# Node stages of a four-layer graph kernel: three stages written as pipelines of batches, rows between stages kept on chip

## The chip, the cores and the metric

The kernel runs on one core of a Trainium2 chip. The metric is the device time of one execution in microseconds; the numbers given for a kernel are the median, the lowest and the highest of its runs. One further execution was recorded by the hardware profiler; all rows come from it.

## The reference

6,250 nodes with rows of 128 float32 numbers, 100,000 edges sorted by destination. Four graph layers follow one another, each with its own message, a reduction over the edges of a destination, an update of the node rows, a residual and a layer normalisation. In between:

```
# attention layers (two):  out = segment_sum(alpha * xl[src], dst) + x @ Wres.T + bias
x1 = layernorm(x + out)
# max layer:  msg = relu([x1[src], x1[dst], w] @ W1 + b1) @ W2 + b2;  agg = segment_max(msg, dst), 0 where no edge
x2 = layernorm(x1 + relu([x1, agg] @ U1 + c1) @ U2 + c2)
# equivariant layer:  s, v = x2[:, :32], x2[:, 32:] as 32 x 3;  s1, v1 = s @ W1_s, v @ W1_v
agg = segment_sum([m0, m1, m2, m3](s1[src], v1[src], edge), dst)        # 256 numbers a node
g = agg @ [W2_s, W2_v];  out = [silu(g_s) + s @ Ws_s, silu(g_gate) * g_v + v @ Ws_v]
x3 = layernorm(x2 + out)
# last layer, dinv = 1/sqrt(degree), 0 without edges
a = segment_sum(dinv[src] * dinv[dst] * x3[src], dst);  out = leaky_relu((share * (x3 + b)) + (a * x3) @ W.T, 0.01)
x4 = layernorm(x3 + out)
```

The code block gives the mathematics in short; constants such as 1/sqrt(32) and the factor of silu are left out.

## The kernel before

The nodes are padded to 49 windows of 128 rows. A **node stage** treats the windows in 7 batches of 7 (`BATCH`, `NBATCH`); a **sweep** treats the edges in 208 groups of 4 tiles of 128 edges, and leaves running sums per tile in a slab in HBM. The order of the whole is written out in `graph_layers`: attention nodes and sweep twice, `max_nodes` (names `mn_`), max sweep (`ms_`), `update_nodes` (`un_`), equivariant sweep (`es_`), `equi_nodes` (`en_`), last sweep (`ns_`), `norm_nodes` (`nn_`). Each stage is a block of its own: all engines end it before the next begins.

In a sweep POOL fetches the source rows by indirect DMAs (`gather_rows`, L504) into a ring of 8 groups, PE multiplies one-hot matrices with them, DVE accumulates, SP stores the slab. In a node stage `load_last` (L522 to L528) reads, for each window, the number of its last tile into a register and issues one DMA for that tile's slab row block: on SP, or on SP and POOL (4 and 3 windows) in `max_nodes`.

The order of work on each engine is written out by hand. `run_batches` takes a list of (lag, function): in step s it calls each function for batch s - lag. Engines wait for each other through semaphores; a `Chain` (`step`) makes an engine wait for its own last instruction.

- `max_nodes` normalises with `layer_moments` on DVE (batch-norm statistics, L1052) and `newton_root` on POOL (15 operations on 7 columns, L1066); ACT applies scale and shift. PE's `bases` (L1272 to L1281) forms for each window three products into one bank: the residual weight times hT, the identity times x, the identity times the scaled own row.
- The other three stages normalise with `normalise` (L1016): DVE subtracts the mean, squares, reduces, ACT takes a square root, DVE multiplies.
- `update_nodes`: aggregate on DVE (L1626), x1 and agg turned by PE, hidden product (L1712), relu, update (L1725), residual and normalisation (L1643), then the products s1, v1 and skip (L1704). x2, sv and skip go to HBM. All loads and stores are issued by SP.
- `equi_nodes`: agg turned, product with WB (L2120), DVE masks it (L2075), ACT takes silu (L2102), DVE gates, adds x2 + skip (added by POOL, L2026), normalises, stores x3 and the scaled rows xd.
- `norm_nodes`: agg times x3 turned and multiplied (L2334), POOL forms share * (x3 + b) (L2273, L2275), DVE adds, scales, takes the leaky maximum, the residual and the normalisation.

`hT` is a tensor on chip, 49 windows wide, which `max_nodes` fills with the turned x1 and the max sweep reads.

## Time and profile before

| | us |
|---|---|
| median of 3 runs | 6282.59 (6281.14 to 6285.74) |
| profiled execution | 6292.49 |
| its span, first to last instruction | 6290.8 |
| busy: PE, DVE, POOL, ACT | 4594.9, 4286.6, 4131.8, 2602.2 |
| granted PE clock, mean | 0.863 |
| HBM read, written | 611.32 MB, 384.11 MB |

The busy times are means over stages with different limits. A timeline row gives the start in us from the span's start, the duration in us, the engine, the line, the operation, what it writes and reads, the shape, how many instructions are merged (x7), and in brackets how long the engine was idle before and what ended that. SPq, ACTq and PEq are the sequencers of these engines. The granted clock is a share of 2.4 GHz: 1 is that, 0.5 is 1.2 GHz.

### The profile page before, as it was taken

How to read it: one execution, taken by the hardware profiler on the slowest of the kernel's cores; microseconds unless marked ns; L12 is line 12 of the kernel's file. 1: busy time of each engine (PE TensorE's matmuls, PEld its weight loads, DVE VectorE, ACT ScalarE, POOL GpSimd, SP SyncE). 2: the span in 40 equal slices, each digit the busy share in tenths (PEclk: the TensorE clock that was granted, in tenths of full speed). 3: DMA queues.
4: the chain of work that ended last, by engine and by line, in shares of the span. 5: the costliest groups of instructions: out<-in, count | busy, mean ns of one | idle time of the engine just before them, and what ended most of it. 6: DMA issues, size and time to landing. Idle time of an engine off the chain costs nothing. (4 is left out here: it accounts for less than half of the span.)

```text
span 6290.8 us, 136761 instructions
## 1 busy us (share of the span) xinstructions
PE 4594.9 (73%) x28125; PEld 3725.1 (59%) x28125; DVE 4286.6 (68%) x15387; ACT 2602.2 (41%) x7258; POOL 4131.8 (66%) x4384
## 2 busy tenths in 40 slices
PE   1788888868888887699998966999999634444442
PEld 0677777757777776577777744766666533333332
DVE  5477777766777776499989964877777654444447
ACT  0266666625666665322222224888888510000000
POOL 1377777736777775577777722777777447777772
PEclk9799999989999999799999987999999855555555
DMA  4487787856788887599999943555555545555553
GB/s 120 132 190 184 182 184 185 183 148 161 182 182 185 183 183 173 146 216 222 211 210 210 212 112 92 158 155 152 153 154 151 151 110 105 106 105 105 106 105 79
DMA packets 1366145, 988.45 MB, mean 157 GB/s; under 512 B 177190, under 2 KB 1296488, under 8 KB 1365782
## 3 DMA queue, kind: packets, MB, share of 16 engines
q1 hardware_dynamic: 805013, 468.73, 29.4%
q0 software_dynamic: 136704, 283.01, 21.1%
q10 hardware_dynamic: 424272, 235.07, 15.1%
q14 instruction: 112, 0.91, 0.0%
q8 instruction: 44, 0.72, 0.0%
HBM read 611.32 MB, written 384.11 MB: 158 GB/s over the span
## 5 line engine op out<-in xcount | busy, mean ns | idle before, releaser
L504 POOL DMA_INDIRECT as_rows<-xl,src x1664 | 1587.4, 954 | 652.4 <-issue 505.4
L504 POOL DMA_INDIRECT es_rows<-sv,src x832 | 816.4, 981 | 253.5 <-issue 252.3
L504 POOL DMA_INDIRECT ms_rows<-ha,src x832 | 796.4, 957 | 272.3 <-issue 251.5
L504 POOL DMA_INDIRECT ns_rows<-xd,src x832 | 787.6, 947 | 284.0 <-issue 253.2
L909 PE MATMUL as_banks<-ident,as_rows 128*128 128x128 f32 x3328 | 679.6, 286 | 312.8 <-DMA as_rows<-xl,src 300.2
L2168 PE MATMUL ns_total<-ns_rows,ns_pick 128*128 128x129 f32 x1664 | 430.0, 439 | 643.4 <-DMA ns_rows<-xd,src 640.7
L2168 PEld LDWEIGHTS ns_total<-ns_rows,ns_pick 128*128 128x128 f32 x1664 | 372.7, 329 | 700.7 <-DVE ns_pick L2180 462.7
L909 PEld LDWEIGHTS as_banks<-ident,as_rows 128*128 128x128 f32 x3328 | 509.7, 193 | 377.5 <-issue 366.2
L2180 DVE TENSOR_SCALAR ns_pick<-iota_f,dstrel 128x128 f32<-128x128 f32 x832 | 263.5, 318 | 573.1 <-PE ns_total L2168 573.1
L910 PE MATMUL as_banks<-as_hot_t,as_xr 128*128 128x128 f32 x3328 | 650.4, 277 | 0.0
L970 DVE SCALAR_TENSOR_TENSOR as_leaky<-as_banks,as_leaky 128x512 f32<-128x512 f32 x416 | 287.6, 691 | 474.0 <-ACT as_leaky L848 423.5
L1011 DVE SCALAR_TENSOR_TENSOR as_acc<-as_acc,as_rescale,as_banks 128x129 f32<-128x129 f32 x1664 | 579.1, 348 | 15.1 <-PE as_banks L930 10.5
L848 ACT ACTIVATE as_leaky<-as_banks 128x512 f32<-128x512 f32 x416 | 248.4, 597 | 808.0 <-PE as_banks L910 788.9
L930 PEld LDWEIGHTS as_banks<-as_rows,as_weight 128*128 128x128 f32 x3328 | 438.0, 192 | 209.3 <-issue 199.7
L1966 DVE SCALAR_TENSOR_TENSOR es_acc<-es_acc,same,es_total 128x256 f32<-128x256 f32 x832 | 395.5, 475 | 212.6 <-PE es_total L1910 211.7
L866 ACT ACTIVATE as_weight_t<-as_masked,as_minus_max 128x128 f32<-128x128 f32 x1664 | 527.7, 396 | 0.0
L910 PEld LDWEIGHTS as_banks<-as_hot_t,as_xr 128*128 128x128 f32 x3328 | 511.9, 194 | 0.0
L1088 ACT ACTIVATE nn_prod_inT<-nn_turned 128x512 f32<-128x512 f32 x7 | 4.2, 598 | 1113.1 <-PE nn_turned L1082 1113.1
L930 PE MATMUL as_banks<-as_rows,as_weight 128*128 128x129 f32 x3328 | 441.6, 275 | 10.9 <-DVE as_acc L1011 10.9
L916 PE MATMUL as_banks<-as_leaky,as_att_all 128*128 128x512 f32 x832 | 426.7, 594 | 0.0
L978 DVE CUSTOM_DVE_ANT_0 as_masked<-as_banks,as_masked 128x128 f32<-128x128 f32 x1664 | 384.4, 287 | 60.0 <-PE as_banks L916 54.6
L1399 ACT ACTIVATE ms_hidden<-ms_banks 128x512 f32<-128x512 f32 x208 | 124.2, 597 | 667.8 <-PE ms_banks L1435 585.9
(355 smaller groups left out, 10874.1 us busy)
## 6 DMA issues: line engine op xcount, KB each, us to landing
slab_att<-as_acc ACTq DMA_DIRECT2D x416, 260.0 KB
as_xr<-xr SPq DMA_DIRECT2D x1664, 64.0 KB
slab_equi<-es_acc SPq DMA_DIRECT2D x208, 512.0 KB
slab_max<-ms_acc ACTq DMA_DIRECT2D x208, 258.0 KB
slab_norm<-ns_acc SPq DMA_DIRECT2D x208, 258.0 KB
as_dst_row<-dst_rows SPq DMA_DIRECT2D x416, 128.0 KB
ms_hb<-hb SPq DMA_DIRECT2D x832, 64.0 KB
as_rows<-xl,src POOLq DMA_INDIRECT x1664
```

The source lines that it names most:

```text
L504: pool.indirect_dma_start(out=rows[:, q, j, 0:width], out_offset=None, in_=table, in_offset=bass.IndirectOffsetOnAxis(ap=t.src[:, n:n + 1] ...
L866: last = act.activation(weight_t[:, q % 2, j, :], masked[:, q % 2, j, :], ACT.Exp, bias=minus_max[:, q % 4, j:j + 1])
L909: pe.matmul(out, rows[:, q, j, 0:D], t.ident[:, :], start=True, stop=False, skip_group_check=True)
L910: last = pe.matmul(out, xr[:, q % 4, j, :], hot_t[:, q % 4, j, :], start=False, stop=True, skip_group_check=True)
L916: pe.matmul(score[:, q % 2].rearrange("p j e -> p (j e)"), att_all[:, :], leaky[:, q % 2, :], start=True, stop=True).then_inc(s_score, 1)
L930: last = pe.matmul(total[:, j // 2, (j % 2) * C:(j % 2 + 1) * C], weight[:, q % 2, j, :], rows[:, q, j, :], start=True, stop=True)
L970: dve.scalar_tensor_tensor(out=leaky[:, q % 2, :], in0=z[:, q % 2, :], scalar=0.2, in1=leaky[:, q % 2, :], op0=ALU.mult, op1=ALU.add).then ...
L978: last = dve.tensor_tensor_reduce(masked[:, q % 2, j, :], score[:, q % 2, j, :], masked[:, q % 2, j, :], 1.0, -BIG, ALU.add, ALU.max, tile ...
L1011: dve.scalar_tensor_tensor(out=acc[:, q % 4, j, 0:C], in0=before, scalar=rescale[:, q % 4, j:j + 1], in1=total[:, j // 2, (j % 2) * C:(j % ...
L1966: dve.scalar_tensor_tensor(out=acc[:, q % 4, j, :], in0=before, scalar=t.same[:, bass.ds(g * GROUP + j, 1)], in1=total[:, j, :], op0=ALU.m ...
L2168: last = pe.matmul(total[:, q % 2, j // 2, (j % 2) * C:(j % 2 + 1) * C], pick[:, q % 2, j, :], rows[:, q, j, :], start=True, stop=True)
L2180: dve.tensor_scalar(pick[:, q % 2, j, :], t.iota_f[:, :], t.dstrel[:, bass.ds(g * GROUP + j, 1)], None, ALU.is_equal).then_inc(s_pick, 1)
```

## The change

Names: `mn_x` is x in `max_nodes` as read by PE's identity product, and x1 as turned; `un_x` is x1 before, x2 after.

- `max_nodes`: x and the own rows have semaphores of their own. `bases` (x by identity over 512 and 384 columns, then the weight product) runs one step earlier; a new function `own_rows` adds the scaled rows, by identity over 512 and 384 columns.
- `update_nodes`: hT stands in for the turned x1; the skip rows, now x2 times (Ws + I), are written over hT; x2 is not stored. Slab loads are shared by SP and POOL, weights are loaded by ACT's queue. Normalisation as in `max_nodes`. Degrees' roots are taken once at the end.
- `equi_nodes`: skip and x2 loads and the x3 store go; x3 is written over hT. Windows without edges read a slab of zeros (`last_equi`), so the masking on DVE goes. Two accumulators of products; normalisation as in `max_nodes`; no square root on ACT.
- `norm_sweep` adds the bias to x3 for all windows ahead of its loop (`x3b`).
- `norm_nodes`: ACT multiplies x3b by the share, PE adds it by identity products, ACT forms 0.01 times the sum, DVE takes the maximum; x3 comes from hT.
- `prepare_schedule`: the table `last_equi` and the zero slab.

PE in `max_nodes`, before, a step in the middle (`mn_prod` and `mn_turned` are products and turning of older batches):

```order
L1269 MATMUL mn_prod<-mn_W,hT 128x128 x7
L1082 MATMUL mn_turned<-ident,mn_x 128x128 x7
L1278 MATMUL mn_base<-att_wt,hT 128x128
L1279 MATMUL mn_base<-mn_x,ident 128x128
L1280 MATMUL mn_base<-mn_scaled,ident 128x128
L1278 MATMUL mn_base<-att_wt,hT 128x128
L1279 MATMUL mn_base<-mn_x,ident 128x128
L1280 MATMUL mn_base<-mn_scaled,ident 128x128
```

and after:

```order
L1246 MATMUL mn_base<-mn_x,ident 128x512
L1246 MATMUL mn_base<-mn_x,ident 128x384
L1249 MATMUL mn_base<-att_wt,hT 128x128 x7
L1238 MATMUL mn_prod<-mn_W,hT 128x128 x7
L1256 MATMUL mn_base<-mn_scaled,ident 128x512
L1256 MATMUL mn_base<-mn_scaled,ident 128x384
L1050 MATMUL mn_turned<-ident,mn_x 128x128 x7
```

The product with the scaled rows stands alone behind the wait for them; x and the weight product of the next batch stand ahead of `mn_prod`.

PE in `update_nodes`, before, one step:

```order
L1082 MATMUL un_left<-ident,un_x 128x128 x7
L1082 MATMUL un_left<-ident,un_agg 128x128 x7
L1704 MATMUL un_right<-un_WP,un_yT 128x256 x7
L1712 MATMUL un_right<-un_inT,un_U 128x512 x2
L1712 MATMUL un_right<-un_inT,un_U 128x384 x2
L1725 MATMUL un_right<-un_U,un_hidT 128x128 x7
L1082 MATMUL un_left<-ident,un_y 128x128 x7
```

and after:

```order
L1699 MATMUL un_hid<-hT,un_U 128x512
L1700 MATMUL un_hid<-un_aggT,un_U 128x512
L1699 MATMUL un_hid<-hT,un_U 128x384
L1700 MATMUL un_hid<-un_aggT,un_U 128x384
L1710 MATMUL un_prod<-un_WP,un_yT 128x256 x7
L1050 MATMUL un_turned<-ident,un_agg 128x128 x7
L1718 MATMUL un_upd<-un_U,un_hidT 128x128 x7
L1050 MATMUL un_turned<-ident,un_x 128x128 x7
```

The turning of x1 is gone, agg is turned a batch ahead, and the last turning waits for a batch that ACT has normalised.

ACT in `equi_nodes`, before, one batch:

```order
L2102 ACT_TABLE_LOAD
L2102 ACTIVATE en_gates<-en_G 128x448
L2104 ACT_TABLE_LOAD
L2104 ACTIVATE en_stats<-en_stats 128x7
L1088 ACTIVATE en_accT<-en_turned 128x512
L1089 ACTIVATE en_accT<-en_turned 128x384
```

and after:

```order
L2068 ACTIVATE en_accT<-en_turned 128x512
L2068 ACTIVATE en_accT<-en_turned 128x384
L2076 ACTIVATE en_gates<-en_prod 128x192 x2
L2076 ACTIVATE en_gates<-en_prod 128x64
L2068 ACTIVATE en_accT<-en_turned 128x512
L2068 ACTIVATE en_accT<-en_turned 128x384
L2085 ACTIVATE hT<-en_y,en_norm 128x128 x7
```

The table loads and the square root are gone; seven normalising rows of an older batch are added.

The diff, cut to its core:

```diff
@@ max_nodes, PE
                 def bases(b):
                     p = b % 2
-                    pe.wait_ge(s_scaled, b + 1)
-                    wait(pe, s_y, b - 1)
-                    for w in range(BATCH):
-                        out = base[:, p, w // 4, (w % 4) * P:(w % 4 + 1) * P]
-                        pe.matmul(out, t.hT[:, b * BATCH + w, :], t.att_wt[1][:, 2, :], start=True, stop=False, skip_group_check=True)
-                        pe.matmul(out, t.ident[:, :], x[:, b % 3, w, :], start=False, stop=False, skip_group_check=True)
-                        last = pe.matmul(out, t.ident[:, :], scaled[:, b % 2, w, :], start=False, stop=True, skip_group_check=True)
+                    pe.wait_ge(s_rows[b % 3], 16 * (b // 3 + 1))
+                    wait(pe, s_y, b - 1)
+                    for c, n in ((0, 4), (1, 3)):
+                        pe.matmul(base[:, p, c, 0:n * P], t.ident[:, :], x[:, b % 3, 4 * c:4 * c + n, :].rearrange("p w n -> p (w n)"),
+                                  start=True, stop=False, skip_group_check=True)
...
+                def own_rows(b):
+                    pe.wait_ge(s_scaled, b + 1)
...
-                run_batches([(4, products), (3, turn), (1, bases)])
+                run_batches([(0, bases), (4, products), (1, own_rows), (3, turn)])
@@ update_nodes
@@ POOL
+                run_batches([(0, slabs), (3, roots)])
+                pool.wait_ge(s_deg, 1)
+                newton_root(pool, step, deg_norm[:, :, :], has[:, :], s_dinv)
...
@@ SP
+                run_batches([(4, out), (0, slabs), (1, rows)])
...
@@ ACT
+                run_batches([(1, hidden), (3, taken), (2, normalised), (0, agg_t), (2, x2_t)])
-                run_batches([(0, inputs), (2, products), (0, hidden), (1, root)])
...
@@ DVE
+                aggregate(0)
+                aggregate(1)
+                scale_weights()
+                for b in range(NBATCH):
+                    residual(b)
+                    if b + 2 < NBATCH:
+                        aggregate(b + 2)
...
@@ PE
+                def turn_out(b):
+                    pe.wait_ge(s_x2, b + 1)
+                    wait(pe, s_aggt, min(b + 3, NBATCH))
+                    wait(pe, s_yt, b)
+                    turn_batch(pe, t, turned, x2[:, b % 2]).then_inc(s_turn2, 1)
@@ equi_nodes
@@ ACT
+                for b in range(NBATCH + 2):
+                    if b < NBATCH:
+                        copies(b, 0)
+                    if 1 <= b <= NBATCH:
+                        gate(b - 1)
+                    if b < NBATCH:
+                        copies(b, 1)
+                    if b >= 2:
+                        normalised(b - 2)
...
@@ DVE
+                run_batches([(0, sums), (1, scaled)])
@@ norm_sweep, DVE
+                dve.wait_ge(s_bias, 16)
+                for b in range(NBATCH):
+                    windows = slice(b * BATCH, (b + 1) * BATCH)
+                    dve.tensor_tensor(t.x3b[:, windows, :], t.hT[:, windows, :], bcast_mid(bias[:, :], BATCH), ALU.add)
@@ norm_nodes
@@ ACT
+                run_batches([(0, shares), (1, slopes), (0, copies), (2, normalised)])
@@ PE
+                def products(b):
+                    pe.wait_ge(s_scaled, b + 1)
+                    wait(pe, s_leaky, b - 1)
+                    pe.matmul(prod[:, p, 0, :], t.ident[:, :], scaled[:, p, 0:4, :].rearrange("p w n -> p (w n)"),
+                              start=True, stop=False, skip_group_check=True)
...
+                    pe.wait_ge(s_pt, b + 1)
```

## Rows read from the trace of the kernel before

**Rows 1.** Page, part 5: line, engine, op; busy us, mean ns; idle us, releaser
```profile
L504 POOL DMA_INDIRECT ns_rows<-xd,src x832 | 787.6, 947 | 284.0 <-issue 253.2
```

**Rows 2.** Stretches: PE, PEld, DVE, ACT, POOL busy us; PEclk, DMA share, GB/s
```profile
2491.00:2606.00 115.00, 64.59 (x441) 62.66 (x441) 40.65 (x226) 48.09 (x133) 34.33 (x126) 0.74 0.51 142
3681.00:3878.00 197.00, 99.23 (x399) 67.23 (x399) 93.02 (x176) 48.88 (x120) 15.26 (x8) 0.74 0.31 84
4965.00:5110.00 145.00, 58.38 (x294) 54.95 (x294) 86.97 (x149) 34.92 (x55) 15.39 (x8) 0.68 0.49 134
5110.00:6161.00 1051.00, 429.99 (x1664) 372.67 (x1664) 457.34 (x1665) 0.00 (x0) 787.65 (x832) 0.50 0.50 105
6161.00:6291.00 130.00, 35.94 (x148) 31.09 (x148) 102.09 (x134) 8.33 (x21) 32.00 (x14) 0.53 0.29 76
```

**Rows 3.** Timeline, DVE, max nodes: start us, us, instruction [idle before, releaser]
```profile
2511.70 1.90 DVE L1212 SCALAR_TENSOR_TENSOR mn_y<-mn_acc,mn_own,mn_base 128x128 f32<-128x128 f32 x7 [2.11 <-PE mn_base L1280]
...
2532.82 1.90 DVE L1212 SCALAR_TENSOR_TENSOR mn_y<-mn_acc,mn_own,mn_base 128x128 f32<-128x128 f32 x7 [3.93 <-PE mn_base L1280]
...
2578.55 1.90 DVE L1212 SCALAR_TENSOR_TENSOR mn_y<-mn_acc,mn_own,mn_base 128x128 f32<-128x128 f32 x7 [11.09 <-PE mn_base L1280]
```

**Rows 4.** Timeline, POOL and DVE, update
```profile
3699.35 2.07 POOL L1576 TENSOR_TENSOR un_y<-un_x,un_c_row 128x896 f32<-128x896 f32 x1 [17.51 <-DMA un_x<-x]
...
3699.51 1.94 DVE L1633 TENSOR_SCALAR un_has<-un_deg 128x7 f32<-128x7 f32 x1
...
3715.52 0.69 DVE L1647 TENSOR_TENSOR un_y<-un_y,un_right 128x512 f32<-128x512 f32 x1 [0.63 <-PE un_right L1725]
...
3855.46 0.69 DVE L1647 TENSOR_TENSOR un_y<-un_y,un_right 128x512 f32<-128x512 f32 x1
```

**Rows 5.** Timeline, DVE, equivariant nodes
```profile
4997.52 0.39 DVE L2080 TENSOR_SCALAR en_gates<-en_gates 128x448 f32<-128x448 f32 x1 [3.60 <-ACT en_gates L2102]
...
5093.35 0.39 DVE L2080 TENSOR_SCALAR en_gates<-en_gates 128x448 f32<-128x448 f32 x1 [0.71 <-ACT en_gates L2102]
```

**Rows 6.** Timeline, DVE and POOL, last node stage
```profile
6180.68 2.98 POOL L2273 TENSOR_TENSOR nn_r<-nn_x,nn_bias 128x896 f32<-128x896 f32 x1 [2.22 <-DMA nn_x<-x]
...
6183.61 0.68 DVE L2298 TENSOR_TENSOR nn_r<-nn_r,nn_prod 128x512 f32<-128x512 f32 x1
...
6273.55 0.69 DVE L2298 TENSOR_TENSOR nn_r<-nn_r,nn_prod 128x512 f32<-128x512 f32 x1
```

**Rows 7.** Timeline, PE, max nodes and update
```profile
2532.62 1.73 PE L1269 MATMUL mn_prod<-mn_W,hT 128*128 128x128 f32 x14
...
2545.75 3.33 PE L1269 MATMUL mn_prod<-mn_W,hT 128*128 128x128 f32 x14 [5.95 <-ACT mn_ha L1089]
...
3709.07 3.27 PE L1712 MATMUL un_right<-un_inT,un_U 128*128 128x512 f32 x8 [1.94 <-ACT un_inT L1089]
...
3867.32 5.69 PE L1704 MATMUL un_right<-un_WP,un_yT 128*128 128x256 f32 x14 [1.07 <-ACT un_yT L1089]
```

**Rows 8.** Timeline, ACT, max nodes
```profile
2531.62 2.14 ACT L1226 ACTIVATE mn_scaled<-mn_own_row,mn_own 128x128 f32<-128x128 f32 x7
...
2535.14 0.60 ACT L1088 ACTIVATE hT<-mn_turned 128x512 f32<-128x512 f32 x1 [1.28 <-PE mn_turned L1082]
...
2541.95 2.80 ACT L1245 ACTIVATE mn_x<-mn_y,mn_norm 128x128 f32<-128x128 f32 x7 [5.83 <-POOL mn_norm L1076]
```

**Rows 9.** Timeline, POOL, max nodes
```profile
2530.72 1.71 POOL L528 DMA_DIRECT2D mn_acc<-slab_att  x3 [1.84 <-issue]
2537.52 0.25 POOL L1069 TENSOR_SCALAR mn_norm<-mn_norm 128x7 f32<-128x7 f32 x1 [5.10 <-DVE mn_norm L1063]
```

**Rows 10.** Timeline, SP and DVE, start of max nodes
```profile
2493.65 1.89 SPq L528 DMA_DIRECT2D mn_acc<-slab_att  x4
...
2498.72 0.17 DVE L541 TENSOR_TENSOR mn_part<-mn_acc,ceiling 128x7 f32<-128x7 f32 x1 [11.18 <-DMA mn_acc<-slab_att]
```

**Rows 11.** Timeline, PE, start of the last sweep
```profile
5117.33 2.09 PE L2168 MATMUL ns_total<-ns_rows,ns_pick 128*128 128x129 f32 x8 [35.27 <-DMA ns_rows<-xd,src]
```

More of the change, by code:

```diff
@@ L1122, in max_nodes @@
         s_in = [sem(f"s_in{p}") for p in range(3)]
+        s_rows = [sem(f"s_rows{p}") for p in range(3)]
         s_dve = sem("s_dve")
@@ L1707, in hidden @@
[L1707 to L1719 removed]
+                    wait(pe, s_yt, b - 2)
@@ L2091, in _ @@
[L2091 to L2105 removed]
+                    z = t.hT[:, b * BATCH:(b + 1) * BATCH, :]
@@ L2127, in norm_sweep @@
+                for b in range(NBATCH + 1):
+                    if b < NBATCH:
+                        turn(b, 0)
+                    if b >= 1:
+                        products(b - 1, (0, 1))
+                    if b < NBATCH:
+                        turn(b, 1)
+                    if b >= 1:
+                        products(b - 1, (2,))
+def norm_sweep(nc, t, W1_b):
     groups = TILES // GROUP
@@ new lines, in outputs @@
+                    wait(dve, s_x4, b - 1)
+                    for w in range(BATCH):
+                        n = b * BATCH + w
+                        last = dve.scalar_tensor_tensor(out=y[:, p, w, :], in0=leaky[:, w, :], scalar=t.dinv_sb[:, n:n + 1], in1=t.hT[:, n, :],
+                                                        op0=ALU.mult, op1=ALU.add)
+                    step(last)
+                    layer_moments(dve, step, y[:, p], stats[:, p], moments[:, p], norm[:, p], s_moments)
+                inputs(0)
@@ L2310, in _, with shares @@
+                for b in range(NBATCH):
+                    if b + 1 < NBATCH:
+                        inputs(b + 1)
+                    outputs(b)
             @block.scalar
             def _(act):
+                def shares(b):
+                    act.wait_ge(s_slab[b % 4], 16 * 4 * (b // 4 + 1))
+                    act.wait_ge(s_slab_rest[b % 4], 16 * (BATCH - 4) * (b // 4 + 1))
+                    wait(act, s_prod, b - 1)
+                    for w in range(BATCH):
+                        last = act.activation(scaled[:, b % 2, w, :], t.x3b[:, b * BATCH + w, :], ACT.Copy, scale=acc[:, b % 4, w, D:C])
+                    last.then_inc(s_scaled, 1)
@@ L2338, in graph_layers @@
+                for b in range(NBATCH):
+                    if b + 1 < NBATCH:
+                        turn(b + 1)
+                    products(b)
 def graph_layers(nc, a, out):
```

703 lines of the change are left out of this document (360 added, 343 removed).

## The prediction

> **What bounds the kernel now.** I read the page's 40 slices first, then the view by stretches: four node stages (one core, 7 batches of 7 windows each) lie between long sweeps over edge tiles. The sweeps are paced by POOL's gathers, 0.947 us each with 0.3 us of issue between them (253.2 over 831) [rows 1], and no instruction inside a sweep's loop changes. So the time must come from the four node stages [rows 2]: 115 + 197 + 145 + 130 = 587 us. In none of them is an engine busy throughout (the highest: DVE 102 of 130 in the last): they are chains. Next the timelines of these stages, engine by engine, for the time from one batch to the next and for what lies ahead of the first and behind the last. What repeats:
> - max nodes (already a pipeline): y begins at 2511.7 and, six batches later, 2578.6: 11.1 us a batch [rows 3];
> - update: 3715.5 to 3855.5 at the residual, 23.3 us a batch; 34 ahead, 23 behind [rows 4];
> - equivariant: 4997.5 to 5093.4 at the gates, 16.0; 32.5 ahead, 17 behind [rows 5];
> - last: 6183.6 to 6273.6 at the first sum, 15.0; 22.6 ahead, 17 behind [rows 6].
>
> **Durations I use.** PE: 14 records (seven float32 products of 128 columns) 1.73 us at the high clock, so 0.22 to 0.25 a product, and 3.33 at the low one; seven transposes are half of that; the hidden layer's eight records of 512 and 384 columns 3.27; the fourteen of 256 columns 5.69 at the low clock, some 4.3 when they follow other work (ACT takes them no faster) [rows 7]. ACT: seven normalising rows 2.80, seven scaled rows 2.14, 512 columns copied 0.60, so a batch 1.1 [rows 8]. DVE: 512 columns 0.69, so 896 about 1.1; y to the end of the moments 4.7, 1.9 of it y [rows 3, 4, 9]. POOL: a root chain of 15 small operations from 2537.5 to the normalising at 2541.9, 4.4; three slab loads with their register loads 1.84 + 1.71 [rows 8, 9]. SP: four slab loads 1.9 from 2493.65, their data used at 2498.7; with register loads and the first issue ahead of them a stage's first slabs are usable after 7 us, and 3.2 after the last issue [rows 10].
>
> **Identity products over 512 columns, max nodes.** Joining columns saves almost nothing: 7 products of 128 take 1.6 to 1.7 us, and the 896 columns at the hidden layer's rate (3.27 for 2 x 896) 1.6. What helps is the order: x and the weight product now stand before the wait for the scaled rows. Loop over two batches: normalise 2.8, take 1.5, scale 2.15, base, y and moments 4.7, root 4.4. The base fell from 4.7 (21 products) to 1.5, or 3 at the low clock, which PE has after its idle 5.95 us [rows 7]. From 11.1 to about 9.6 a batch: -9, and -1 at the start. Term: **-10** (bounds -3, if POOL and ACT keep the pace, and -18).
>
> **Update.** Gone: the x1 transposes and copies (hT already holds them), x2 and skip through HBM, DVE's centring passes, the square roots. Step, from PE's hidden product at 0: hidden 3.3; ACT's relu until 4.4; products of batch b-2 with ACT taking them until 7.5; ACT normalises b-1 until 10.3, copies agg until 11.4; PE turns x2 until 12.4. The new wait of that turn is on ACT's copy of agg(b+1); behind it on PE stands the next hidden product. Root loop: update ends at 9.2, residual and moments 5.1, root 4.4, so norm(b-1) is there at 19 minus a step, plus 1 to 2 us of held POOL (below): 12.5 to 13.5 a step; I take **13**. Slab loop: SP stores sv before it loads, so taken(b-2) to aggregate(b+2) is 0.4 + 3 + 1.9 + 3.2 + 2.8 = 11.3 us; it fits. Start: slabs usable at 7 to 8 instead of 17.8 us, since weights go through ACT's queue: hidden(0) at 3695. The first two steps take 20 together, then 4 x 13: hidden(6) at 3767. Behind it: 8.5 to the update, 5.1, 4.4, 2.8, turn and copy 2.8, last products 5.7 at the low clock, store and hand-over 5: 3802 instead of 3878.5. Term: **-77** (-55 at 16.5 a step, -90 at 11).
>
> **Equivariant.** Gone: two table loads a batch, skip and x2 loads, x3's store, centring. Loop over two batches: gates, sums and moments 5.5, root 4.4, normalise 2.8, then copies and products to the next gates 3.5: 16.2, or 8.1 a batch; POOL's own work is 4.4 + 3.6 = 8.0. With held roots and a part of PE's work at the low clock (28 records 6.7 against 3.5) I take **9.3**. Start: slabs at 8 instead of 17.7, gates at 22: 4987; 6 x 9.3; behind it 5.5 + 4.4 + 2.8 + 1.4 + 6 = 20: 5063 instead of 5110. Term: **-47** (-25 at 13, -55 at 8).
>
> **Last.** POOL's two 896-column passes go (up to 2.98 each), ACT gets 7 scaled rows and two slope passes, 7.1 us a batch in all. PE's turn, identity and products are 8.0 us at the low clock (0.53 there now [rows 2]) and stand between ACT's two copies: 1.1 + 8.0 + 1.1 = 10.2; at the high clock the root loop gives 8.6 to 9.4. I take **10**. First leaky value after 24 us, six steps less the missing turn 58, then 1.9 + 2.7 + 4.4 + 2.8 + 6 = 18: 100 instead of 129. Term: **-29** (-15 at 12.3, -38 at 8.6).
>
> **Added elsewhere.** Three DVE operations and a 128 KB store in the preparation: +1. Seven 896-column adds ahead of the last sweep: 7.6 us plus the bias load, while PE gets the first rows only 7 us in [rows 11]; picks come about 5 us later. Behind them wait PE and the gather of group 8, which is issued 40 us in; DVE's 457 us are spread over 208 groups, 2.2 of the 5.0 us of each, PE's 2.1, so they catch up [rows 2]: 0 (bounds 0 and +8; the upper one is the cover gone). Fewer HBM tables: 0 (bounds -10 and +10, 0.2% of the sweeps).
>
> **Sum.** -10 - 77 - 47 - 29 + 1 = -162 us. The profiled execution took 6292.5 (span 6290.8, 1.7 around it), so 6130.5; it lies 9.9 above the median of 6282.6, so I forecast **6121**.
>
> **A rule against the change.** Where POOL's 2.07 us pass ran, a 7-element DVE operation took 1.94, and POOL's pass 2.98 instead of 2.07 beside a DVE one [rows 4, 6]: they hold each other up. So each small root operation can stand behind a DVE pass of 1.1; in update and last, two or three such passes fall into a chain: +2 us. I took half of that.
> The Trainium skill (SBUF — State Buffer, "Who interferes with whom") says the pair of ports is an exclusive lock, taken by a DVE instruction with two SBUF inputs against a GpSimd instruction that reads SBUF. By that rule, the waits above are this lock, and every aggregate and every last sum in the new stages meets the root chains; that is rival B.
>
> **Rivals.**
> A. The forecast: steps 13, 9.3, 10, 9.6. Chance 0.62; its own range 6095 to 6148.
> B. Roots held, or late slabs: each step 2.5 us longer in the three rewritten stages, 18 x 2.5 = 45 us less: 6166. For: the 1.94 above; against: in max nodes the same root chain takes 4.4 with DVE busy at its side. Chance 0.17.
> C. PE stays at the high clock since it rests less, and loops close at 11.5, 8, 8.5, 9: 9 + 8 + 9 + 4 = 30 us more: 6091. For: the 1.73 us in the dense part of max nodes [rows 7]; against: means of 0.53 to 0.74 in the four stages [rows 2]. Chance 0.17.
> D. Slower than before: gathers. The tables lie elsewhere in HBM. 4,160 gathers at +0.04 us would cost 166 us and eat the gain; from there on it is slower, at +0.05 about 6330. Against: the issue, not the landing, paces them. Chance 0.03.
> That the change doesn't do what it says: if only traffic fell and the chains stayed, only heads go (-10 each): 6250. Chance 0.01.
>
> **Numbers.** 0.2% is about what a measurement of this kernel can tell. Range 6080 to 6175 (A, most of B and C). Faster 0.96, same 0.01, slower 0.03.
>
> **What would show it.** Right: steps of 13, 9.3, 10 and 9.6 us between batches; stages of about 120, 98, 100 and 105 us; no table load in the equivariant stage; gathers still 0.95 us. Wrong: a step over 15 in update (which wait ends it: POOL's norm or the slabs?); root chains over 6 us; a sweep that grew by over 10 us, above all the last one's start.

## The result, and the profile after

The changed kernel took 6137.65 us (median of 4 runs, 6129.97 to 6138.6), the kernel before 6282.85 (4 runs on the same chip): ratio 0.9766, 95% interval 0.9749 to 0.9783, so 145 us or 2.3% faster. In a second set of 5 runs the ratio was 0.9768 (0.9753 to 0.9782). The forecast was 6121 in a range of 6080 to 6175.

The stages, in us: a node stage is read from its first instruction, a sweep from its first gather. Of both kernels a second trace was taken, and the last column but one has the lengths of the stage in all traces of the changed order in which nothing of it was edited:

| part | before | before, 2nd trace | after | after, 2nd trace | all unedited, changed kernel | forecast |
|---|---|---|---|---|---|---|
| up to the max nodes | 2491.7 | 2480.5 | 2488.1 | 2489.2 | 2481.8 to 2491.5 | |
| max nodes | 114.8 | 113.0 | 110.3 | 110.3 | 106.1 to 110.3 | 104.8 |
| max sweep | 1075.0 | 1077.4 | 1074.4 | 1077.6 | | |
| update | 197.7 | 194.0 | 121.2 | 121.2 | 120.9 to 129.9 | 120.7 |
| equivariant sweep | 1085.9 | 1082.2 | 1086.4 | 1085.7 | | |
| equivariant nodes | 145.8 | 144.7 | 90.3 | 90.1 | 89.5 to 93.3 | 98.8 |
| last sweep | 1050.9 | 1052.1 | 1053.2 | 1053.7 | 1052.3 to 1054.9 | 1050.9 |
| last nodes | 129.0 | 129.0 | 112.4 | 112.9 | 110.1 to 112.9 | 100.0 |

The first pair of spans differs by 154.5 us (6290.8 and 6136.3), the second by 132.3 (6273.0 and 6140.7); the mean, 143.4, is close to the 145 of the medians. A single trace can lie 10 us beside its kernel's median, and the parts before the first changed stage alone scatter by 11.

The view by stretches of the kernel after, one row for each node stage and the last sweep, beside [rows 2] (PE, PEld, DVE, ACT, POOL busy us; granted clock, DMA share, GB/s):

```profile
2488.00:2598.00 110.00, 64.57 (x301) 48.10 (x301) 40.95 (x226) 47.76 (x133) 34.28 (x126) 0.79 0.54 148
3673.00:3794.00 121.00, 78.90 (x350) 56.83 (x350) 51.80 (x174) 55.91 (x147) 47.80 (x145) 0.84 0.32 84
4880.00:4970.00 90.00, 45.68 (x294) 42.02 (x294) 41.57 (x170) 37.52 (x98) 42.04 (x127) 0.78 0.42 109
4971.00:6023.00 1052.00, 429.92 (x1664) 372.66 (x1664) 465.55 (x1671) 0.00 (x0) 790.02 (x832) 0.50 0.50 105
6024.00:6136.00 112.00, 41.18 (x176) 29.85 (x176) 46.87 (x190) 46.34 (x126) 38.27 (x126) 0.68 0.22 59
```

VectorE's work fell by 41, 45 and 55 us in the update, equivariant and last stages (in [rows 2]: 93.02, 86.97, 102.09), ScalarE's and the pool's (GpSimd, POOL in the rows) rose there, and the granted clock rose in all four (from 0.74, 0.74, 0.68, 0.53). Still no engine is busy throughout. The page's row for the gathers, beside [rows 1]: they have not slowed down in the mean.

```profile
L507 POOL DMA_INDIRECT ns_rows<-xd,src x832 | 790.3, 950 | 263.3 <-issue 253.2
```

The steps from batch to batch, as [rows 3] to [rows 6] show them for the kernel before (VectorE's timeline; the equivariant stage at ScalarE's last gates of the first and the last batch):

```profile
2508.91 1.90 DVE L1181 SCALAR_TENSOR_TENSOR mn_y<-mn_acc,mn_own,mn_base 128x128 f32<-128x128 f32 x7 [2.87 <-PE mn_base L1256]
...
2569.12 1.90 DVE L1181 SCALAR_TENSOR_TENSOR mn_y<-mn_acc,mn_own,mn_base 128x128 f32<-128x128 f32 x7 [6.93 <-PE mn_base L1256]
...
3693.10 0.69 DVE L1657 TENSOR_TENSOR un_y<-un_x,un_upd 128x512 f32<-128x512 f32 x1 [6.52 <-PE un_upd L1718]
...
3768.20 0.69 DVE L1657 TENSOR_TENSOR un_y<-un_x,un_upd 128x512 f32<-128x512 f32 x1 [5.79 <-PE un_upd L1718]
...
4899.94 0.23 ACT L2076 ACTIVATE en_gates<-en_prod 128x64 f32<-128x64 f32 x1 [0.98 <-PE en_prod L2151]
...
4950.14 0.23 ACT L2076 ACTIVATE en_gates<-en_prod 128x64 f32<-128x64 f32 x1 [0.21 <-PE en_prod L2151]
...
6042.61 0.69 DVE L2344 TENSOR_TENSOR nn_leaky<-nn_small,nn_prod 128x512 f32<-128x512 f32 x1 [7.72 <-ACT nn_small L2388]
...
6117.54 0.69 DVE L2344 TENSOR_TENSOR nn_leaky<-nn_small,nn_prod 128x512 f32<-128x512 f32 x1
```

A sixth of each difference: 10.0 us a batch in the max nodes (11.1 before), 12.5 in update (23.3), 8.4 in equivariant (16.0), 12.5 in the last stage (15.0).

### The profile page after: what moved, and what is told of

The parts are those of the page before. It is cut to its first block and busy times, and to the rows that moved or that the text cites. A ratio compares the mean times of both kernels' runs of the same rounds, so it can differ in the third digit from the quotient of the medians.

```text
span 6136.3 us, 137016 instructions
## 1 busy us (share of the span) xinstructions
PE 4566.6 (74%) x27964; PEld 3686.4 (60%) x27964; DVE 4155.8 (68%) x15471; ACT 2649.5 (43%) x7433; POOL 4201.2 (68%) x4750
## 5 line engine op out<-in xcount | busy, mean ns | idle before, releaser
L2368 ACT ACTIVATE nn_scaled<-x3b,nn_acc 128x128 f32<-128x128 f32 x49 | 15.1, 398 | 1066.5 <-DMA nn_acc<-slab_norm 1066.5
## 6 DMA issues: line engine op xcount, KB each, us to landing
as_dst_row<-dst_rows SPq DMA_DIRECT2D x416, 128.0 KB
```

## The experiments

Every experiment is the changed kernel with the edit shown. Where no ratio is given there was one execution, and it is read by its stages. Stages that an edit doesn't touch give further samples of the unedited stage; they are the last column but one of the table.

**The last stage: TensorE's order.** The stage was to run at 10 us a batch and took 12.5, in truth 13.7 to 14.1, since its last step has no next batch and takes 5.7. One step of it, from the timelines of VectorE, TensorE, ScalarE and VectorE again, in order of time:

```profile
6056.74 0.69 DVE L2344 TENSOR_TENSOR nn_leaky<-nn_small,nn_prod 128x512 f32<-128x512 f32 x1 [7.28 <-ACT nn_small L2388]
...
6062.50 1.09 DVE L2338 TENSOR_TENSOR nn_prod_in<-nn_acc,hT 128x896 f32<-128x896 f32 x1
...
6063.65 1.76 PE L1050 MATMUL nn_turned<-ident,nn_prod_in 128*128 128x128 f32 x7 [8.03 <-DVE nn_prod_in L2338]
6065.20 1.91 PE L2407 MATMUL nn_prod<-nn_scaled,ident 128*128 128x512 f32 x2
6066.90 1.05 PE L2409 MATMUL nn_prod<-nn_scaled,ident 128*128 128x384 f32 x2
6067.79 1.72 PE L2413 MATMUL nn_prod<-nn_WT,nn_prod_inT 128*128 128x128 f32 x14
...
6069.55 0.60 ACT L2387 ACTIVATE nn_small<-nn_prod 128x512 f32<-128x512 f32 x1 [7.34 <-PE nn_prod L2413]
...
6070.63 0.69 DVE L2344 TENSOR_TENSOR nn_leaky<-nn_small,nn_prod 128x512 f32<-128x512 f32 x1 [7.04 <-ACT nn_small L2388]
```

The rows close a circle over one batch. VectorE forms leaky, y and moments (5.76 us from 6056.74), then the product inputs of the next batch (1.1). TensorE has waited 8.03 us for these, since turn(b+1) stands ahead of products(b) in its order. The turn, identity products and products take 5.9, the slopes 1.1: 13.9 us. The work of batch b thus waits for the end of batch b-1.

```
 for b in range(NBATCH):
+    products(b)
     if b + 1 < NBATCH:
         turn(b + 1)
-    products(b)
```

> The changed kernel with one edit in the last node stage: TensorE's order is products(b) and then turn(b+1), where it was turn(b+1) and then products(b). Theory L (a loop over one batch): after the change the stage runs at 12.5 us a batch because VectorE's inputs(b+1) stand behind the moments of batch b-1, TensorE's turn(b+1) waits for them and products(b) stand behind that turn. With the products first they are done while VectorE is still at batch b-1, and the step is what VectorE has to do in a batch, near 7 us of work plus its waits for the roots: 8 to 9 us. The stage goes from 112.4 us to 84 to 92, the time from 6137.7 to about 6112. Rival P (the pool's roots, 5.8 us, and ScalarE's passes behind them set the step): the step stays at 12 to 12.5 us and the stage within 3 us of 112. Rival C (TensorE falls to its low clock, granted 0.68 in this stage, and its turns, products and identities at low clock take 4.7 us and more a batch): the step falls to 10 to 11 us only, the stage to 98 to 104.

Measured: ratio 0.9728 (0.9712 to 0.9744), last stage 81.9 us, 30.5 less than 112.4, step 8.3. VectorE's timeline now:

```profile
6057.02 0.69 DVE L2344 TENSOR_TENSOR nn_leaky<-nn_small,nn_prod 128x512 f32<-128x512 f32 x1 [1.63 <-ACT nn_small L2388]
...
6065.77 0.69 DVE L2344 TENSOR_TENSOR nn_leaky<-nn_small,nn_prod 128x512 f32<-128x512 f32 x1 [1.89 <-ACT nn_small L2388]
```

Theory L holds; the stage gave even more than its 84 to 92, and neither rival's price fits. Two lines in another order are worth almost twice what the rewriting of this stage had brought.

**Two Newton steps in place of three**, in all four stages.

```
-    for _ in range(3):
+    for _ in range(2):
```

> The changed kernel with two Newton steps in place of three in every root of the four node stages: each chain on the pool is four instructions shorter (14 become 10), about 1.3 us of 4.4 and 1.7 us of 5.9. It leaves a part of the computation out and shows how far each stage's step hangs on that chain. If the chain is inside a loop over two batches (theory T), a step falls by half of it, 0.7 to 0.8 us: update stage 121.2 to about 116, equivariant stage 90.3 to about 87, max nodes 110.3 to 108 or 110. If the chain is in a loop over one batch, a step falls by 1.3 to 1.7 us and a stage by 9 to 12. If it is beside the loop (theory N, my reading for the last stage, where VectorE, TensorE and ScalarE's slopes make the loop), only the one chain at the stage's end shows: 1.3 to 2 us, last stage 112.4 to about 110.5.

Measured: last stage 109.3 us with the step still 13.7: the root is beside its loop, as theory N says. Equivariant 83.8 (90.3): gates 7.2 us apart in the mean in place of 8.4. The means hide that the first and the last step are short in both kernels; the four in the middle fell from 9.2 to 7.8. The pool's timeline in the equivariant stage of this run says what sets them:

```profile
4904.56 0.20 POOL L1044 TENSOR_TENSOR en_norm<-en_norm 128x7 f32<-128x7 f32 x1
4906.59 1.71 POOL L532 DMA_DIRECT2D en_acc<-slab_equi  x3 [1.83 <-issue]
4908.32 0.53 POOL L1037 TENSOR_SCALAR en_norm<-en_norm 128x7 f32<-128x7 f32 x1
```

A root ends, 1.83 us of index reads and 1.71 of slab issues follow, and the next root starts at once and takes 4.3: 7.8 us, the step. In the changed kernel the same three parts follow each other without a wait in the same place, with roots of 5.2 to 6.0 us there. So the pool's own work paces the middle of this stage, and neither of the two loops through the root that the expectation priced. (A chain has 15 instructions and 11 in this run, not 14 and 10.)

Update 120.6 (120.9 to 129.9 unedited) and max nodes 105.5 (106.1 to 110.3): just below their scatter, and in update less than the 5 us of theory T.

**ScalarE finishes a batch before the next**, in update and equivariant, with skip rows on chip, wide products and the single table kept.

```
 # update
-run_batches([(1, hidden), (3, taken), (2, normalised), (0, agg_t), (2, x2_t)])
+run_batches([(1, hidden), (3, taken), (1, normalised), (0, agg_t), (2, x2_t)])
 # equivariant
-if b >= 2:
-    normalised(b - 2)
+if b >= 1:
+    normalised(b - 1)
```

> The changed kernel with one thing undone in the update and in the equivariant stage: ScalarE's normalised(b) stands one step earlier in its order, right behind gate(b) or hidden(b) and ahead of the next batch's work, as in a kernel that finishes a batch before the next; everything else stays (skip rows on chip, wide products, no table load). Theory P (the gain of both stages is the overlap of the batches): ScalarE then stands for moments and root in every step. Equivariant stage: 5.0 of sums and moments, 5.0 to 5.8 of root, 2.8 of normalising, 2.2 of copies and 2 of gates, 17 to 19 us a step in place of 8.4, and the stage goes from 90.3 us to 135 to 155, where it was 145.8 before. Update stage: 1.1 + 1.8 + 5.5 + 5.8 + 2.8 + 2.2 and TensorE's hidden products, 19 to 23 us a step in place of 12.5, and the stage from 120.5 or 122 to 160 to 185, where it was 197.7. Rival Q (the gain came from what no longer goes through memory and from fewer and wider instructions): the steps grow by 3 us at most, and the stages to 110 and 140 at most.

Measured: 6269.75 us, within 0.1% of the kernel before (6267.26 beside it). Equivariant 136.6 us with a step of 16.7, update 206.8 us with 27.2 in the middle. The view of waits of this kernel in its update stage (us in total, times, longest):

```profile
ACT un_x L1618 <- POOL un_norm L1044: 87.2, 7, 13.1
```

ScalarE now waits for every root. The steps are longer than those of the kernel before (23.3 and 16.0), so theory P holds for them: the overlap of the batches is what made them short, and without it the two stages together are back at their old time (343.4 us, before 343.5). But that sum hides a second, smaller gain, which this edit leaves in place: the start. From the first instruction to the first residual of the update stage, and to the first gates of the equivariant one, the kernel before took 34.0 and 32.5 us, the changed one 20.3 and 19.5, and this run 21.1 and 19.9. So some 13 us of the gain of each stage come from what stands ahead of the first batch, where weights go through ScalarE's queue, two engines load the slabs and some rows are not loaded any more; which of these gives how much was not tried. My price for update was too low (19 to 23 us a step): TensorE's turn waits for the late normalising too, and its hidden products stand behind that turn.

**The last sweep's start.** Forecast was no change; it took 2.3 us more. The second trace of the kernel before has 1052.1, the lowest of the changed order 1052.3, so the length alone settles nothing; the rows do. The 801st gather is issued 1001.1 us after the first in the kernel before, and 1003.8 and 1004.2 in the two traces of the changed one. The pool's timeline at the sweep's start in the changed kernel, with VectorE's row of the seven additions (4972.98 to 4980.08):

```profile
4972.11 0.96 POOL L507 DMA_INDIRECT ns_rows<-xd,src  x1 [0.30 <-issue]
4973.38 1.51 POOL L507 DMA_INDIRECT ns_rows<-xd,src  x1 [0.30 <-issue]
4975.19 1.70 POOL L507 DMA_INDIRECT ns_rows<-xd,src  x1 [0.30 <-issue]
...
4979.20 1.70 POOL L507 DMA_INDIRECT ns_rows<-xd,src  x1 [0.30 <-issue]
...
4972.98 7.10 DVE L2239 TENSOR_TENSOR x3b<-hT,ns_bias 128x896 f32<-128x896 f32 x7 [2.70 <-DMA ns_bias<-in_L_gnn_W_b_dram]
```

The gathers issued beside the additions take 1.51 to 1.70 us, the one before them 0.96. The edit puts the bias into a PSUM bank, so that each addition has one operand in SBUF:

```
+pe.matmul(bias_bank[:, 0:D], t.ident[:, :], bias[:, :], start=True, stop=True).then_inc(s_bank, 1)
-dve.tensor_tensor(t.x3b[:, windows, :], t.hT[:, windows, :], bcast_mid(bias[:, :], BATCH), ALU.add)
+dve.tensor_tensor(t.x3b[:, windows, :], t.hT[:, windows, :], bcast_mid(bias_bank[:, 0:D], BATCH), ALU.add)
```

> The changed kernel with one edit at the start of the last sweep: the seven additions of the bias to the rows (x3b) read the bias from a PSUM bank, into which one identity product has put it, and so have one SBUF operand in place of two. Theory H (VectorE's pass with two SBUF operands holds the pool's issue of gathers): beside these additions the gathers took 1.51 to 1.70 us in place of 0.95; with one operand in PSUM they take 0.95 to 1.0, and the sweep falls from 1053.2 us back to 1050.5 to 1051.5. Rival D (the gathers at the start of a block are slow for their own reason, or any VectorE pass of 1 us holds them): they stay at 1.5 us and more while the additions run, and the sweep stays at 1053.

Measured: sweep 1051.6 us. The pool's rows and VectorE's, of that run:

```profile
4971.64 0.94 POOL L507 DMA_INDIRECT ns_rows<-xd,src  x1 [0.30 <-issue]
4972.89 0.94 POOL L507 DMA_INDIRECT ns_rows<-xd,src  x1 [0.30 <-issue]
...
4967.07 7.07 DVE L2244 TENSOR_TENSOR x3b<-hT,ns_bias_bank 128x896 f32<-128x896 f32 x7 [3.53 <-PE ns_bias_bank L2211]
```

VectorE adds as long as before (7.07 us), and the gathers beside it take 0.94 to 0.95. Theory H holds: not a VectorE pass as such, but one with two SBUF operands holds up the issue of a gather. The two runs that carried this edit on have 1050.0 and 1049.6 us, and in the three runs with the edit the 801st gather comes 1000.3 to 1002.2 us after the first.

**The max nodes.** Here 10 us were forecast and 4.5 came (3.6 between the means of two traces each; 5.7 against the mean of the six unedited ones, 108.2). One step of the changed kernel, from the timelines of TensorE and ScalarE, in order of time:

```profile
2545.96 1.77 PE L1256 MATMUL mn_base<-mn_scaled,ident 128*128 128x512 f32 x4 [0.85 <-ACT mn_scaled L1195]
2547.57 0.93 PE L1050 MATMUL mn_turned<-ident,mn_x 128*128 128x128 f32 x7
...
2548.53 0.60 ACT L1056 ACTIVATE hT<-mn_turned 128x512 f32<-128x512 f32 x1 [2.52 <-PE mn_turned L1050]
...
2553.57 2.15 ACT L1195 ACTIVATE mn_scaled<-mn_own_row,mn_own 128x128 f32<-128x128 f32 x7 [0.52 <-ACT mn_ha L1057]
...
2555.77 1.77 PE L1256 MATMUL mn_base<-mn_scaled,ident 128*128 128x512 f32 x4 [0.58 <-ACT mn_scaled L1195]
```

This too is a circle over one batch: own_rows, the turn, then on ScalarE copies, normalised, taken and the next scale, on which own_rows wait again, 9.8 us. ScalarE does not wait for the pool's root in it; in six traces of this order it does so only for the first batch. The loop over two batches of the prediction is therefore not the one that closes here. Three orders and one width were tried. First TensorE:

```
-run_batches([(0, bases), (4, products), (1, own_rows), (3, turn)])
+run_batches([(1, own_rows), (0, bases), (4, products), (3, turn)])
```

> The changed kernel with one edit in the max node stage: TensorE's order in a step is own_rows(s-1), bases(s), products(s-4), turn(s-3), where it was bases(s), products(s-4), own_rows(s-1), turn(s-3). Theory O (order): own_rows, on which the y rows wait, stand behind bases of the next batch at the start (6.4 us for two of them at low clock) and behind products, which wait for ScalarE's copy, later on (idle 4.69 us ahead of mn_prod). With own_rows first the head of the stage falls by about 3 us and the step from 10.0 to about 9.3, the stage from 110.3 us to 100 to 104. Rival S (ScalarE): a step is ScalarE's work, 47.8 us over seven batches with its waits for turns, and what moves ahead on TensorE comes back as a wait of the copies: the stage stays within 2 us of 110.3. It tells also why the stage gave 4.5 us where 10 were forecast.

Measured: 133.2 us, and neither theory had that. TensorE's timeline of that run:

```profile
2547.76 3.35 PE L1256 MATMUL mn_base<-mn_scaled,ident 128*128 128x512 f32 x4 [7.34 <-ACT mn_scaled L1195]
2550.91 2.73 PE L1246 MATMUL mn_base<-mn_x,ident 128*128 128x512 f32 x4
2553.48 1.72 PE L1249 MATMUL mn_base<-att_wt,hT 128*128 128x128 f32 x14
2555.04 1.73 PE L1238 MATMUL mn_prod<-mn_W,hT 128*128 128x128 f32 x14
2556.60 0.93 PE L1050 MATMUL mn_turned<-ident,mn_x 128*128 128x128 f32 x7
2564.80 2.07 PE L1256 MATMUL mn_base<-mn_scaled,ident 128*128 128x512 f32 x2 [7.27 <-ACT mn_scaled L1195]
```

All of bases and products now stand between own_rows and the turn, ScalarE's copies wait for the turn, and the next scale, on which own_rows wait, stands behind these copies: the same circle, now of 17.0 us. In the kernel as it is, bases and products are done ahead of the wait. The second order takes the turn out of the circle and so breaks it:

```
-run_batches([(0, bases), (4, products), (1, own_rows), (3, turn)])
+run_batches([(3, turn), (0, bases), (4, products), (1, own_rows)])
```

> The changed kernel with one edit in the max node stage: TensorE's order in a step is turn(s-3), bases(s), products(s-4), own_rows(s-1), where turn(s-3) stood last. With own_rows first the stage had grown to 133.2 us. Theory A (ScalarE stands while TensorE does own_rows and the turn): in a step ScalarE does scale and exps, and then its copies wait for a turn that TensorE issues behind own_rows, which wait for that scale (idle 2.52 us ahead of each copy, 4.36 to 5.00 where TensorE is at low clock). The turn needs nothing of this step, so at the head of TensorE's row it is done before ScalarE comes to the copies: a step falls from 9.8 to 11.5 us (10.0 in the mean) to what ScalarE or TensorE work in it, 6.8 to 8.5 us, and the stage, 105.5 to 110.3 us in four runs of the same order, to 92 to 101. Rival B (the roots on the pool, or the loads of slabs and rows, 3.00 and 1.79 us of wait seen ahead of bases): the step stays above 9.5 us and the stage above 103.

Measured: 104.9 us, the step 10.0 in the mean, 8.4 and 13.4 by turns: theory A falls. ScalarE now waits for the root (1.11 to 6.40 us ahead of its normalised rows) in place of the turn. With the circle gone, the loop over two batches of the prediction closes, at the same 10.0. ScalarE's taken is a part of both:

```
-run_batches([(1, scale), (0, exps), (3, copies), (2, normalised), (4, taken)])
+run_batches([(1, scale), (0, exps), (4, taken), (3, copies), (2, normalised)])
```

> The changed kernel with one edit in the max node stage: ScalarE's order in a step is scale(s-1), exps(s), taken(s-4), copies(s-3), normalised(s-2), where taken(s-4) stood last. With the turn first on TensorE the step stayed at 10.0 us in the mean, and ScalarE then waited for the roots (2.21 to 6.40 us). Theory R (a loop over two batches through the root sets the step: sums and moments 4.6, root 4.4 to 4.9, normalising 2.8, taken and its issue 1.6, scale 2.15, own_rows 1.67 to 3.3, y again): taken out of it gives 0.8 us a step, and the stage falls from 105.5 to 110.3 us to 100 to 104. Rival C (TensorE's low clock, which a shorter step doesn't lift): the stage stays at 105 to 110.

Measured: 99.4 us, and 99.9 in the last run below, which has the edit too; the step 9.3. This is 6.7 us below the lowest unedited trace, a little under the range of theory R. TensorE's order is again the old one here, so it is first of all the circle over one batch that got shorter: the taking now stands in the time in which ScalarE waited for the turn. It is out of the loop over two batches as well, and the run doesn't tell how much of the gain each of the two gives. The time of this run, 6138.99 us, shows nothing of the 8 us, since its update stage took 128.0.

The last of the four takes the joining back:

```
-for c, n in ((0, 4), (1, 3)):
-    pe.matmul(base[:, p, c, 0:n * P], t.ident[:, :], x[:, b % 3, 4 * c:4 * c + n, :]...)
+for w in range(BATCH):
+    pe.matmul(base[:, p, w // 4, (w % 4) * P:(w % 4 + 1) * P], t.ident[:, :], x[:, b % 3, w, :]...)
 # and own_rows in the same way
```

> The changed kernel with one part undone in the max node stage: the identity products (of x and of the scaled rows) are again seven of 128 columns each in place of one of 512 and one of 384. Theory E (as forecast: columns count, not instructions): TensorE's busy time for them is the same within 0.2 us a batch (1.67 us for a batch of either at high clock) and the stage stays in the range of 105.5 to 110.3 us that four runs of the same order show. Rival J (joining saves the weight load and a gap at each product): each batch of narrow products takes 0.3 us and more longer, the step grows by 0.6 us and more and the stage to 112 to 116, near the 114.8 of the kernel before.

In this run the node rows come out wrong, for a reason that no run shows, so it is read for its times alone. Measured: 108.8 us, inside the unedited range. Its identity products, beside the wide ones of the changed kernel:

```profile
2505.75 1.73 PE L1256 MATMUL mn_base<-mn_scaled,ident 128*128 128x128 f32 x14
```

```profile
2507.20 1.67 PE L1256 MATMUL mn_base<-mn_scaled,ident 128*128 128x512 f32 x4
```

1.73 us in 14 records against 1.67 in 4: 0.06 a batch. Theory E, joining is worth nothing; rival J falls.

**Both kernels once more.**

> The kernel before once more, for a second trace of it: four runs of the changed order showed the max node stage at 105.5 to 110.3 us and the update stage at 120.5 to 127.2, without an edit in either. If the stages of the kernel before scatter as much, its 114.8 us of the max node stage may be 109 to 120 in another run, and the gain of 4.5 us of that stage isn't told from none. If they don't scatter, the four stages come out within 1 us of 114.8, 197.7, 145.8 and 129.0.

> The changed kernel once more, on the chip of the run beside it, for its ratio there (0.9766, 0.9749 to 0.9783, so far) and a second trace. Its stages are expected where the unedited stages of the other runs lay: max nodes 105.5 to 110.3 us, update 120.6 to 127.9, equivariant 89.5 to 92.6, last 110.1 to 112.4.

Their stages are in the table. The kernel before scatters by 0 to 4 us a stage. The gain of the max nodes is small, but both its traces (113.0 and 114.8) lie above all six of the changed order.

**Putting it together.** Three edits: the two that had helped, and in the last stage

```
-run_batches([(0, shares), (1, slopes), (0, copies), (2, normalised)])
+run_batches([(1, slopes), (0, shares), (0, copies), (2, normalised)])
```

> The changed kernel with three edits together: the last node stage with TensorE's products(b) ahead of turn(b+1), as measured (81.9 us in place of 112.4, a step of 8.26 us); the bias in a PSUM bank, as measured (gathers of 0.95 us beside the additions); and new, ScalarE's order in the last stage with slopes(b) ahead of the next batch's shares. Theory T (a loop over two batches through the root now sets the step: moments and root 5.9, normalising 2.8, shares 2.15, slopes 1.1, outputs 5.7, 17.6 us for two): shares are out of it, the step falls to 7.4 to 7.9 us, and the stage to 76 to 80. Rival V (VectorE's 6.8 us of work a batch and TensorE's low clock set it): the step stays at 8.0 us and more, the stage within 1.5 us of 81.9. The time against the kernel before: 0.9720 by the last stage's first edit alone (0.9728 measured), 0.971 to 0.972 with all three.

Measured: ratio 0.9717 (0.9704 to 0.973); last stage 80.9 us, mean step 7.9, the middle ones 8.2 to 8.8 as before: the stage as rival V had it, the step at the edge of theory T. The cause is neither's. The pool's timeline in that stage:

```profile
6047.73 0.20 POOL L1044 TENSOR_TENSOR nn_norm<-nn_norm 128x7 f32<-128x7 f32 x1
6049.84 1.72 POOL L532 DMA_DIRECT2D nn_acc<-slab_norm  x3 [1.91 <-issue]
6051.59 0.28 POOL L1037 TENSOR_SCALAR nn_norm<-nn_norm 128x7 f32<-128x7 f32 x1
...
6056.12 0.20 POOL L1044 TENSOR_TENSOR nn_norm<-nn_norm 128x7 f32<-128x7 f32 x1
```

A root ends, 1.91 us of index reads and 1.72 of slab issues follow, and the next root starts at once and takes 4.7: 8.4 us, the step. The pool is the bound in these steps; in the later ones, without slab loads, it waits 1.5 to 3.3 us for VectorE's moments. So in the last run SP issues all seven slabs of a batch there, and the edit of the max nodes is added:

```
 # SP
+load_last(nc, sp, mybir.EngineType.SP, t, b, slice(4, BATCH), t.slab_norm, acc[:, b % 4], s_slab_rest[b % 4])
 # pool
-run_batches([(0, slabs), (3, roots)])
+run_batches([(0, roots)])
```

> The changed kernel with the three edits of the last stage and sweep (0.9717 of the time before, last stage 80.9 us, step 7.86), ScalarE's taken(s-4) ahead of copies(s-3) in the max node stage (99.4 us in place of 105.5 to 110.3), and one new thing: in the last stage SP issues all seven slab loads of a batch, where the pool issued three of them. Theory G (the pool is now the bound of the last stage: 1.9 us of index reads and 1.7 us of issues stand ahead of each root of 4.6, 8.2 us, which is the step): the root starts with the moments, the step falls to 6.9 to 7.4 us, less 2 to 3 us at the stage's start where the first slabs come later, and the stage to 76 to 80 us. Rival V (VectorE's 6.8 us and TensorE's low clock): the step stays at 7.8 us and more, and the stage grows to 82 to 84 by the later start. The time against the kernel before: 0.9700 to 0.9708.

Measured: ratio 0.971 (0.9697 to 0.9723), 6099.23 us. The step fell to 7.7 (7.4 to 7.7 late in the stage), but its first leaky value comes 17.4 us in, where it came 15.0 in, and the stage has 81.8 us: neither theory, a draw of the two. The pool now waits 1.5 to 3.0 us ahead of each root after the first, so it is no bound any more; what sets the 7.7 stays open. The max nodes kept their 99.9. The update stage took 129.9 in the profiled run, so that its two gains don't show. Against three edits the intervals overlap; both are faster than the changed kernel by some 0.5%, 33 to 37 us.

**What the scatter of the update stage is.** Its lengths without an edit go with the granted clock of the stretch: 120.9 to 121.2 us at 0.84 (four traces), 122.9 to 123.5 at 0.82 (three), 127.9 to 129.9 at 0.78 (three). The stretch of the update stage in the last run:

```profile
3666.00:3796.00 130.00, 86.73 (x350) 61.47 (x350) 51.92 (x174) 56.00 (x147) 48.23 (x146) 0.78 0.30 78
```

Against 0.84 of the clock and 78.90 us of TensorE in the kernel after, it has 0.78 and 86.73. TensorE's rows of one hidden layer, in that run and in the kernel after:

```profile
3731.59 1.91 PE L1699 MATMUL un_hid<-hT,un_U 128*128 128x512 f32 x2
3733.30 1.91 PE L1700 MATMUL un_hid<-un_aggT,un_U 128*128 128x512 f32 x2
```

```profile
3735.13 1.02 PE L1699 MATMUL un_hid<-hT,un_U 128*128 128x512 f32 x2
3735.99 1.02 PE L1700 MATMUL un_hid<-un_aggT,un_U 128*128 128x512 f32 x2
```

The same two products take 1.91 at the low level (granted clock 0.50, 1.2 GHz) and 1.02 at the high one (1.00, 2.4 GHz). In both runs TensorE had waited 3.41 us for ScalarE's normalised rows just before. In the last run the steps of 15.8 to 15.9 us have a clock of 0.78 and 0.79, those of 11.5 to 11.6 one of 1.00. Why it falls in some executions of the same instructions and not in others stays open.

## Why the prediction was right, and where it was wrong

- **Update, -77**: measured -76.5 (-74.7 between the means of two traces each, -71.9 with all ten unedited traces of the changed order). The step was to be 13 and was 12.5. The roots held up beside the aggregate, which rival B feared, are there: five of the seven root chains took 6.0 to 6.2 us in place of 4.4, which just meets the prediction's own sign of being wrong. In the first one (3698.19 to 3704.19) two of the 15 operations stand behind VectorE's passes; the pool's timeline has them at 0.86 and 1.13 in place of 0.20. It costs little, since ScalarE waits for a root in only one of the five middle steps (1.38 us), and two Newton steps left the stage at 120.6. So its root loop does not pace most steps; what is left is its other line, TensorE and ScalarE in turn at 12.4. That both had nearly the same size is luck. What I had not seen is that the length of the stage moves by 8 us with TensorE's clock.

```profile
3698.53 0.86 POOL L1039 TENSOR_TENSOR un_norm<-un_norm 128x7 f32<-128x7 f32 x1
3699.47 1.13 POOL L1040 TENSOR_TENSOR un_norm<-un_norm 128x7 f32<-128x7 f32 x1
```

- **Equivariant, -47**: measured -55.5, the end of its bounds. The table loads are gone, 13 of 1.28 us, as forecast. First gates came after 19.5 us (22 forecast), and 8.4 a batch in the mean (9.3). The allowance for held roots was right: the roots took 5.2 to 6.0 us, and the four middle steps 9.2. What was mis-sized is the count: the sum took six such steps, but the first and the last took 6.4 and 6.9, since the pool's roots and slab loads are, by its timeline, not in their way yet or no longer.
- **Max nodes, -10**: measured -4.5. The start was to give 1 and cost 0.9 (bases(1), 3.1 us, stand ahead of own_rows(0)), the end cost 1.3, and the step was 10.0 and not 9.6. The step of the prediction that failed is its loop: it named one over two batches through the root, and the rows show one over one batch, through the turn, in which ScalarE waits 2.52 us. The terms listed for the loop could have said so, as they add up to 10.1 us for the kernel before, which ran at 11.1. The forecast of 9.6 came near for another reason, and the term stayed inside its bounds.
- **Last, -29**: measured -16.6. This is the step that was wrong in kind. The prediction summed ScalarE's and TensorE's work, 1.1 + 8.0 + 1.1 = 10.2, as the circle. The circle is another: VectorE's 5.8 of outputs, its 1.1 of inputs, TensorE's 5.9 and 1.1 of slopes, 13.9. I had gone through each engine's work but not through what stands ahead in TensorE's order, turn(b+1) before products(b), with an input that VectorE forms only after the batch before. The bound of -15 at 12.3 us covered the mean step of 12.5 by its size, not by its reason: that is luck. The stage's start was better than thought (first leaky value after 18.7, not 24).
- **Last sweep, 0**: measured +2.3, inside its bounds of 0 and +8, by another mechanism than the one weighed. I asked who waits for the late picks (nobody, as forecast) and not what the additions do to the gathers at their side. The Trainium skill (SBUF — State Buffer, "Who interferes with whom") calls the pair of ports an exclusive lock between a DVE instruction with two SBUF inputs and a GpSimd one that reads SBUF; I had weighed this rule for the roots alone. The traces agree in that the gathers' issue is slowed by two operands in SBUF and not by one: 1.70 against 0.95 us. The same section of the Trainium skill also says that a `tensor_tensor` was seen not to stall a DMA; here such an addition of two SBUF tensors does lengthen the issue of one that takes its row indices from SBUF, and the measurement decides.
- **Rivals.** B's and C's mechanisms were both seen and both in part: roots held to 6.0 us in update, and a high clock through much of update (0.84 in the stretch). D did not come: gathers 0.950, 0.958 and 0.982 us in the three sweeps (0.947, 0.957 and 0.981 before). That only the heads go is excluded by the steps, though the heads gave some 13 us in update and in equivariant each.
- **The sum.** -162 was forecast, -150.8 for the same stages measured, which is 11 of the 16.6 us by which 6121 missed; the other 5 are the parts without an edit and the scatter of single traces about their medians, which the sum took as 9.9 for the kernel before alone. That the total came out at 16.6 us owes something to luck too: the two stages whose loop was named wrongly gave 18 us too little, and the equivariant stage 8.5 too much.

## What to carry to other kernels

When batches are pipelined by hand, write the circle for each engine's order: for each instruction that waits, what stands behind it on its engine, and whether that would have been ready before. Work that is ready goes ahead of work that waits for the batch before; two swapped lines gave 30 us in the last stage, and another swap cost 25 in the max nodes. Look for the circle over one batch first, and ask for each of its members which wait really stands ahead of it in the rows. And beside gathers, give VectorE's long passes an operand in PSUM; whether that also frees the small operations of a root was not tried.

## What the runs showed of the hardware

- A VectorE addition of 896 columns with two SBUF operands makes the indirect DMA issue beside it 1.51 to 1.70 us long, in place of 0.95; with one operand in PSUM it stays at 0.94 to 0.95, and the addition takes the same 1.01 us.
- Identity products in fp32 over 896 columns cost nearly the same joined (512 and 384 columns, 1.67 us) and as seven of 128 (1.73 us), at the high clock.
- A root chain of 15 small operations on the pool takes 4.4 us alone and 6.0 to 6.2 beside VectorE's passes in the update stage.
- The same stage of the same kernel takes 121, 123 or 128 to 130 us, with a granted clock of 0.84, 0.82 or 0.78 in its stretch.
